# Two buffers for the split h2 T, transposed through two banks and partly a step ahead; triangles packed; calls reordered

## The edit

1. ht_hi and ht_lo get two buffers, used in turn by pair (i % 2). Room for them comes from the four triangle buffers (tl_hi, tl_lo, tg_hi, tg_lo), which now hold the 10 blocks of 128 x 128 of the upper triangle instead of 16. W_grav is split into the second ht buffer instead of tg.
2. The four transpositions of a pair go through banks 0 and 1 instead of 0 to 3. Those of the first batch (f = 0, 1) are called at the end of the step before, around gram_grav; those of the second at the head of the step.
3. The calls of all engines, and the loads, stand in another order, in start, step and last. At the start, layer 0 of the first batch now stands ahead of the triangle of W_lang.

```diff
-        tl_hi, tl_lo = sb("tl_hi", [128, NB, N], fp32r), sb("tl_lo", [128, NB, N], fp32r)
+        tl_hi, tl_lo = sb("tl_hi", [128, 10 * 128], fp32r), sb("tl_lo", [128, 10 * 128], fp32r)
...
-        ht_hi, ht_lo = sb("ht_hi", [128, NB, 2 * C], fp32r), sb("ht_lo", [128, NB, 2 * C], fp32r)
+        ht_hi, ht_lo = sb("ht_hi", [128, 2, NB, 2 * C], fp32r), sb("ht_lo", [128, 2, NB, 2 * C], fp32r)
...
-        HT_BANK = [L1_BANK[j] for j in (0, 1, 2, 3)]
+        HT_BANK = [L1_BANK[j] for j in (0, 1, 0, 1)]
...
+        TRI = (0, 4, 7, 9)
+        def tri_at(t, d, n):
+            return t[:, (TRI[d] - d) * 128 + n.start:(TRI[d] - d) * 128 + n.stop]
...
             def h2_transpose(i, f, late):
...
-                if late:
-                    pe.wait_ge(*((s_vlo, 4 * i), (s_rows, i), (s_dist, 2 * i - 1), (s_dist, 2 * i))[f])
+                if f >= CB:
+                    pe.wait_ge(s_htlo, 4 * i + f - CB + 1)
+                elif late:
+                    pe.wait_ge(s_zlo, 8 * i)
+                    pe.wait_ge(*((s_vlo, 4 * i), (s_rows, i))[f])
...
             def v_block(i, f):
...
+                elif f == 0:
+                    pe.wait_ge(s_dist, 2 * i - 1)
...
             def ht_high(i, f):
                 act.wait_ge(s_ht, 4 * i + f + 1)
                 if i == 0:
                     act.wait_ge(s_ml, 4)
-                act.wait_ge(s_v, 4 * i)
-                act.wait_ge(s_zg, 4 * i)
-                copy(ht_hi[:, :, f * 128:(f + 1) * 128],
+                elif i == 1:
+                    act.wait_ge(s_mg, 4)
+                else:
+                    act.wait_ge(s_v, 4 * i - 4)
+                    act.wait_ge(s_zg, 4 * i - 4)
+                    act.wait_ge(s_gg, 2 * i - 2)
+                copy(ht_hi[:, i % 2, :, f * 128:(f + 1) * 128],
...
             def tg_high(d):
-                act.wait_ge(s_mg, 4)
+                act.wait_ge(s_mg, d + 1)
...
             def start():                 # TensorE
-                ml_block(0)
-                ml_block(1)
                 adj_h(0, 0, 0)
                 adj_h(0, 0, 1)
                 adj_h(0, 0, 2)
                 adj_h(0, 0, 3)
                 q_row(0, 0)
+                v_to_row(0, 0)
+                ml_block(0)
+                ml_block(1)
                 ml_block(2)
-                v_to_row(0, 0)
+                total(0, 0)
                 ml_block(3)
-                wov_block(0)
-                wov_block(1)
...
             def step(i, ahead):          # TensorE, head
                 adj_h(p, 0, 0)
                 other_grav(i - 1, 0)
-                adj_h(p, 0, 1)
-                h2_transpose(i, 0, True)
-                other_grav(i - 1, 1)
-                h2_transpose(i, 1, True)
                 h2_transpose(i, 2, True)
                 h2_transpose(i, 3, True)
+                adj_h(p, 0, 1)
+                other_grav(i - 1, 1)
                 adj_h(p, 0, 2)
                 adj_h(p, 0, 3)
                 z_lang(i, 0)
...                                      # and its end
+                v_block(i, 3)
+                attend(i, p, 1, 0, True)
                 attend(i, p, 1, 1, True)
-                v_block(i, 3)
+                rows_of(i)
                 gram_grav(i, 0)
+                h2_transpose(p, 0, True)
+                h2_transpose(p, 1, True)
                 gram_grav(i, 1)
-                rows_of(i)
...
             def last():                  # TensorE, towards the end
+                rows_of(PAIRS - 1)
                 gram_grav(PAIRS - 1, 0)
-                rows_of(PAIRS - 1)
+                gram_grav(PAIRS - 1, 1)
                 other_grav(PAIRS - 1, 0)
-                gram_grav(PAIRS - 1, 1)
                 v_block(PAIRS - 1, 3)
                 other_grav(PAIRS - 1, 1)
```

More of the change, by code:

```diff
@@ L332, in start @@
                 h_low(0, 0)
+                adj_mask()
                 norm_scale(0, 0, 1)
@@ L364, in step @@
                 if ahead:
+                    norm_scale(0, p + 1, 0)
+                inverse_norm(i, 0)
+                if ahead:
                     h_low(p + 1, 0)
-                inverse_norm(i, 0)
+                inverse_norm(i, 1)
                 norm_scale(1, p, 1)
-                inverse_norm(i, 1)
             def last():
@@ L551, in start @@
                 ha_high(0, 0, 1)
-                weight_high(1, 1)
+                h_make(0, 1)
                 columns(0, 0)
-                tl_high(1)
                 ha_high(0, 0, 2)
                 v_rows(0, 0)
+                weight_high(1, 0)
+                p_high(0, 0, 0)
+                weight_high(0, 0)
+                p_high(0, 0, 1)
+                tl_high(0)
+                weight_high(3, 0)
+                tl_high(1)
                 ha_high(0, 0, 3)
-                p_high(0, 0, 0)
@@ L570, in start @@
                 ha_high(0, 1, 1)
-                wov_high(1)
                 columns(0, 1)
-                ha_high(0, 1, 2)
+                keep_copy(0, 0)
                 v_rows(0, 1)
+                wov_high(0)
                 p_high(0, 1, 0)
                 p_high(0, 1, 1)
+                wov_high(1)
+                p_high(0, 1, 2)
+                ha_high(0, 1, 2)
+                wov_high(2)
                 ha_high(0, 1, 3)
-                p_high(0, 1, 2)
-                wov_high(2)
+                wov_high(3)
@@ L624, in start @@
                 z_high(0, 1, 0, s_zg)
+                p_high(1, 1, 1)
+                p_high(1, 1, 2)
+                half_lang(0, 1)
+                p_high(1, 1, 3)
                 ha_high(1, 1, 3)
-                p_high(1, 1, 3)
-                half_lang(0, 1)
                 z_high(0, 1, 1, s_zg)
-                keep_copy(0, 1)
+                h_make(2, 0)
                 z_high(0, 1, 2, s_zg)
-                h2_make(1, 0)
                 z_high(0, 1, 3, s_zg)
                 rz_rows(1, 1)
-                h_make(2, 0)
+                row_copy(0)
+                v_high(0, 3, False)
+                h2_make(1, 0)
+                ht_high(1, 0)
+                ht_high(1, 1)
+                h2_make(1, 1)
                 half_grav(0, 0)
-                h2_make(1, 1)
-                v_high(0, 3, False)
                 half_grav(0, 1)
@@ L641, in step @@
                 p = i + 1
[L642 to L646, removed]
                 ht_high(i, 2)
                 ht_high(i, 3)
+                ha_high(p, 0, 0)
                 exponentials(i - 1, 0)
+                ha_high(p, 0, 1)
+                k_scaled(i - 1, 0)
+                columns(p, 0)
+                v_rows(p, 0)
                 z_high(i, 0, 0, s_zl)
-                columns(p, 0)
-                k_scaled(i - 1, 0)
-                v_rows(p, 0)
+                z_high(i, 0, 1, s_zl)
+                ha_high(p, 0, 2)
+                kt_high(i - 1, 0)
+                ha_high(p, 0, 3)
+                z_high(i, 0, 2, s_zl)
                 p_high(p, 0, 0)
[L655 to L658, removed]
                 p_high(p, 0, 1)
@@ L662, in step @@
                 v_high(i, 0, True)
+                h_make(p, 1)
+                v_high(i, 1, True)
+                exponentials(i - 1, 1)
                 z_high(i, 0, 3, s_zl)
-                exponentials(i - 1, 1)
-                h_make(p, 1)
-                ha_high(p, 0, 3)
                 keep_copy(i, 0)
                 rz_rows(p, 0)
+                k_scaled(i - 1, 1)
                 ha_high(p, 1, 0)
-                v_high(i, 1, True)
-                k_scaled(i - 1, 1)
+                half_lang(i, 0)
                 kt_high(i - 1, 1)
-                half_lang(i, 0)
                 ha_high(p, 1, 1)
                 columns(p, 1)
+                v_rows(p, 1)
+                v_high(i, 2, True)
+                z_high(i, 1, 0, s_zg)
+                half_lang(i, 1)
+                p_high(p, 1, 0)
                 ha_high(p, 1, 2)
+                z_high(i, 1, 1, s_zg)
+                p_high(p, 1, 1)
+                z_high(i, 1, 2, s_zg)
                 ha_high(p, 1, 3)
-                v_high(i, 2, True)
-                v_rows(p, 1)
-                p_high(p, 1, 0)
+                p_high(p, 1, 2)
+                p_high(p, 1, 3)
+                z_high(i, 1, 3, s_zg)
+                h2_make(p, 0)
                 if ahead:
                     h_make(p + 1, 0)
[L683 to L691, removed]
                 rz_rows(p, 1)
                 v_high(i, 3, True)
-                h2_make(p, 0)
+                keep_copy(i, 1)
+                row_copy(i)
+                ht_high(p, 0)
+                ht_high(p, 1)
+                half_grav(i, 0)
                 h2_make(p, 1)
-                half_grav(i, 0)
                 half_grav(i, 1)
             def last():
-                row_copy(PAIRS - 2)
-                ht_high(PAIRS - 1, 0)
-                ht_high(PAIRS - 1, 1)
                 ht_high(PAIRS - 1, 2)
@@ L857, in v_block, with gram @@
                 for d in range(NB):
```

(129 more changed lines are left out.)

359 lines of the change are left out of this document (173 added, 186 removed).

## The program it belongs to

```python
def layer0(h):                      # h: b, c, n
    q = einsum('c,bcn->bn', wq, h); k = einsum('c,bcn->bn', wk, h)
    s = leaky_relu(q[:, None, :] + k[:, :, None], 0.01)
    agg = einsum('bcn,bmn->bcm', h, softmax(s, -1))
    return relu(einsum('oc,bcm->bom', adj, agg) + bm[None, :, None])

def layer1(h):                      # h: b, n, d
    z_l, z_g, v = h @ W_lang.T, h @ W_grav.T, h @ W_V.T
    zn  = z_l / norm(z_l)
    A_l = relu(zn @ zn.T) * not_eye
    A_g = exp(-max(sq + sq.T - 2 * z_g @ z_g.T, 0) / (2 * sigma**2)) * not_eye
    K   = w_l * rownorm(A_l * adj) + (1 - w_l) * rownorm(A_g * adj)
    return (K @ v) @ W_O.T
```

## Baseline

| | |
|---|---|
| median of 3 runs | 1152.27 us |
| the profiled execution's own time | 1152.17 us |
| its span | 1150.5 us |
| PE busy | 1119.3 us (97%), 6576 matmuls |
| PE weight loads busy | 976.6 us (85%) |
| DVE busy | 932.6 us (81%) |
| ACT busy | 591.7 us (51%) |
| POOL busy | 312.7 us (27%) |
| chain that ended last | PE 92%, DVE 6%, issue 1%, ACT 1% |
| mean granted TensorE clock | 0.997 of full speed |

### Profiler output for the unedited kernel

The page is one execution under the profiler, slowest core; times in us unless marked ns, Lnnn a source line. Parts: engine busy times, 40 slices in busy tenths (PEclk is TensorE's granted clock), DMA queues, the critical chain, the costliest instruction groups (busy, mean ns, idle before and its releaser), DMA issues.

```text
span 1150.5 us, 19783 instructions
## 1 busy us (share of the span) xinstructions
PE 1119.3 (97%) x6576; PEld 976.6 (85%) x6576; DVE 932.6 (81%) x2753; ACT 591.7 (51%) x1166; POOL 312.7 (27%) x361
## 2 busy tenths in 40 slices
PE   6999999999999999999999999999999999999996
PEld 5878888888888888888888888888888888888885
DVE  6887788888888888888888888888888888887745
ACT  6554545546545554554556455554645455464423
POOL 2332223223222332322233231323313232231201
PEclk9999999999999999999999999999999999999999
DMA  5000011010101101010110101001010010100001
GB/s 205 20 19 19 20 37 38 19 39 37 37 20 37 38 20 38 19 56 19 38 37 19 38 19 47 29 26 49 19 37 20 37 38 19 38 36 20 1 19 56
DMA packets 20661, 39.67 MB, mean 34 GB/s; under 512 B 1488, under 2 KB 2128, under 8 KB 20560
## 3 DMA queue, kind: packets, MB, share of 16 engines
q1 hardware_dynamic: 20560, 38.41, 9.7%
HBM read 21.63 MB, written 16.78 MB: 33 GB/s over the span
## 4 chain that ended last, share of the span: by engine, by line
PE 92%; DVE 6%; issue 1%; ACT 1%; DMA 0%; POOL 0%; SPq 0%; DVEq 0%; ACTq 0%
PE bank L743 28%; PE bank L745 27%; PE bank L744 27%; PE bank L749 3%; DVE ht_lo L1135 3%; PE bank L890 2%; PE bank L806 2%; PE bank L918 1%; DVE g_g L1292 1%; PE bank L825 1%; DMA p_f<-w_lang_dram 0%; DVE hab L1172 0%; DVE z_lo L1135 0%; DVE bn L1148 0%; DVE p_lo L1135 0%
## 5 line engine op out<-in xcount | busy, mean ns | idle before, releaser
L295 POOL TENSOR_TENSOR rstd<-var,minus_half 128x2 f32<-128x2 f32 x64 | 47.0, 734 | 411.5 <-DVE var L1162 411.5
L743 PE MATMUL bank<-ht_hi,z_hi 128*128 128x256 f32 x512 | 146.4, 286 | 1.0 <-DVE z_lo L1135 1.0
L744 PE MATMUL bank<-ht_lo,z_hi 128*128 128x256 f32 x512 | 144.8, 283 | 0.0
L745 PE MATMUL bank<-ht_hi,z_lo 128*128 128x256 f32 x512 | 144.7, 283 | 0.0
L383 ACT ACTIVATE z_hi<-bank 128x512 fp32r<-128x512 f32 x128 | 74.6, 596 | 125.7 <-PE bank L745 124.8
L743 PE MATMUL bank<-p_hi,ha_hi 128*128 128x512 f32 x256 | 103.8, 405 | 0.0
L743 PE MATMUL bank<-wov_hi,ht_hi 128*128 128x512 f32 x256 | 103.2, 403 | 0.0
L313 POOL TENSOR_TENSOR p_sum<-p_sum,p_f 128x512 f32<-128x512 f32 x64 | 91.6, 1431 | 36.1 <-DVE p_f L1205 31.2
L745 PE MATMUL bank<-wov_hi,ht_lo 128*128 128x512 f32 x256 | 100.4, 392 | 0.0
L744 PE MATMUL bank<-wov_lo,ht_hi 128*128 128x512 f32 x256 | 100.3, 392 | 0.0
L745 PE MATMUL bank<-p_hi,ha_lo 128*128 128x512 f32 x256 | 100.2, 391 | 0.0
(11 more groups left out here) (166 smaller groups left out, 3213.9 us busy)
## 6 DMA issues: line engine op xcount, KB each, us to landing
x_in<-x_dram SPq DMA_DIRECT2D x32, 512.0 KB, 3.7
out_dram<-keep SPq DMA_DIRECT2D x32, 512.0 KB, 2.8
p_f<-w_lang_dram SPq DMA_DIRECT2D x2, 512.0 KB, 5.1
x<-w_o_t_dram SPq DMA_DIRECT2D x2, 512.0 KB, 9.0
keep<-w_v_dram SPq DMA_DIRECT2D x2, 512.0 KB, 9.5
h<-w_grav_dram SPq DMA_DIRECT2D x2, 512.0 KB, 11.5
k_f<-adj_ext_dram SPq DMA_DIRECT2D x1, 258.0 KB, 5.8
adjz<-adj_dram SPq DMA_DIRECT2D x1, 256.0 KB, 11.3
```

Of the source, the lines that this page charges most:

```text
L295: pool.tensor_tensor(rstd[:, j], var[:, j], minus_half[:], ALU.pow).then_inc(s_rstd[layer], 1)
L743: pe.matmul(o, a_hi, b_hi, start=first, stop=False)
L744: pe.matmul(o, a_hi, b_lo, start=False, stop=False)
L745: return pe.matmul(o, a_lo, b_hi, start=False, stop=last)
```

## A guess before measuring

TensorE was taken to set the time, so only its idle time could be won: -3 (steps) - 1 (last pair) - 2 (end) + 2 (start) = -4 us from 1152.27, about 1148.3 us, range 1143 to 1155.

## Measured

Run time went down by 0.88%.

| | before | after |
|---|---|---|
| median of 6 runs, us | 1151.94 (1151.29 to 1153.20) | 1142.19 (1140.35 to 1142.41) |
| span of the profiled execution, us | 1150.5 | 1140.2 |
| PE busy, us | 1119.3 | 1112.4 |
| PE weight loads busy, us | 976.6 | 975.7 |
| DVE busy, us | 932.6 | 917.8 |

The ratio is 0.9912, with an interval of 0.9899 to 0.9925: 10 us faster, where 4 were forecast. The count of matmuls is the same, 6576.

A forecast was written before the change was run, and what follows sets the result against it.

The forecast's parts named there:

- Only TensorE's idle time can be won, and the steady state has 2.33 us of it in 666: Middle of the kernel: TensorE busy 663.67 of 666 us, no matmul removed, so at most 2.33 us of idle time to win.
- Which wait goes: Steps: z_lang's wait for ht_lo, 4.0 us in 15 waits, mostly goes through early transpositions; minus 3 us.
- The start, plus 2 us: First matmul starts 2 us later, q and v rows uncovered cost about 2 more, about 2 repaid; net plus 2.
- The end, minus 3 us: Last pair: most of the 1.67 us ht_lo wait goes, minus 1; g_g wait of 1.42 us and earlier VectorE preparations, minus 2.
- The strongest other side, a new wait each step behind the early copies on ScalarE: 14 steps: half_grav behind the early copy waits 0.5 us each, 7 us, start costs 4, near 1157 us; slower: chance 0.20.

## Review

### Why the prediction was right about the side and wrong about the size

**The main cause.** The kernel is 10 us faster because TensorE no longer stops at the head of each step. Before, the subtractions that make the low part of the transposed h2 stood four in a row on VectorE, 2.47 us, and the first product with the triangle of W_lang waited for the last of them. Now two run in the step before, under the Gram product, and the last of the other two ends at 604.99 us in the step shown, 0.35 us before the product needs it. Thirteen steps, from one call in the work of pair 2 to the same call for pair 15 in both traces, take 875.25 us instead of 884.29, 0.69 us less each. With all four transpositions, copies and subtractions put back at the head of the step (with the order and banks they had there), and two buffers and the new order kept elsewhere, a step took 68.11 us and the kernel 1155.7 us, beside 1153.4 for the kernel before: the whole gain was gone. One other order at the head alone, in the kernel before with its one buffer, made it slower: 1159.9 us.

**"Only TensorE's idle time can be won, and the steady state has 2.33 us of it in 666": this step failed.** The forecast took the recorded idle time as the bound and expected 3 us from the steps. The 13 steps gave 9.0: 3.0 of idle time and 6.0 of time recorded as busy, with 5227 matmuls in both. A matmul of 256 columns is recorded as 0.28 us long, but in a stream the next starts 0.12 us later. A stop of 0.39 us so shows as 0.23 us of idle, and one of 0.2 us between two transpositions showed only among the weight loads. The trace before held the lost time in two other places. The weight loads are idle for 0.44 and 0.21 us at these stops in every step, 8.4 us in the 13 steps. And the last 12 matmuls of adj_h (layer 0's product with adj) take 1.92 us from first start to the start of what follows, where 12 x 0.12 = 1.44 us is the pace of the stream; in the changed kernel they take 1.52.

**Which wait goes: right. What it takes: half of it.** The wait for ht_lo was named, and that two transpositions with 2.6 us of other work behind them would hide it. In the changed kernel its 15 small instances are gone. But the forecast treated the early transpositions as enough, with the second buffer as their means. The buffer is needed in this order of calls: with one buffer and the calls still ahead, ScalarE stood until the last Gram product had read it, the layer norm's output behind these copies came late, and the kernel took 1168.8 us, 69.06 us a step; with that output made ahead of the copies one buffer was not tried. And the early transpositions are not enough: put alone into the kernel before, all other calls as they were, they made it 1163.5 us. The reason is that the row of inverse norms shares a bank with them and has to move ahead, where TensorE waits for GpSimd, 5.7 us once at the start and in each step. With the changed kernel's start and end and the old order of the step around the early transpositions, a step took 68.07 us, no less than before. Moving one VectorE instruction of 0.16 us ahead, from which GpSimd makes those norms, brought it to 67.63 us and the kernel from 1152.6 to 1147.1 us. Of the remaining 0.30 us a step, 0.29 is one more stop, ahead of the row of q, for a maximum (q_top) that VectorE makes late in the old order and 0.9 us before it is needed in the new one. This is read from the two traces; no run moved it alone.

**The start, plus 2 us: wrong.** Its first half came as said. The first matmul starts 2.5 us later (12.30 instead of 9.77), and the rows of q and v stop TensorE for 0.65 and 1.21 us with nothing to cover them. But more was repaid than the 2 us allowed: up to the same call in the work of pair 2, at 147.66 us before and 147.53 after, the changed kernel is 0.1 us ahead. Between 20 and 60 us TensorE had been idle for 2.2 us and is now for less than 0.1. In the whole stretch its recorded idle time rose by 1.1 us, from 15.4 to 16.5, and its busy time fell by 1.2, from 132.25 to 131.01, so here too a part of what was won had been booked as work; which stops it was is left open. The clock repaid nothing. Before, after stops between 65 and 71 us, it averaged 0.83 between 70 and 80 us, and 21 matmuls of z_lang took 6.5 us; after, 21 of them take 4.9 us there. But the lower clock (1.2 of 2.4 GHz) has only moved: from 20 to 30 us, after the stops for q and v, it now averages 0.83, where it was 1.00 before.

**The end, minus 3 us: about a third of it came.** From the same call in the work of pair 15 on, the kernel is 1.1 us faster. The wait for ht_lo in the last pair fell from 1.67 to 1.2 us, not to nothing. That of 1.42 us for g_g is gone, as forecast. A wait of 1.8 us for the first batch's k_f stands where one of 0.9 us stood before its transposition: most of what was won at g_g is waited out there, probably because TensorE now comes to it sooner than VectorE can serve it.

**The strongest other side, a new wait each step behind the early copies on ScalarE: did not come.** ScalarE's half of the gravity matrix of the first batch (half_grav) starts at 598.83 us in a step of the changed kernel, and the transposition that needs it at 601.42, with no wait recorded.

The sum of -4 us was thus made of -3 for the steps (was -9.0), -3 for the end (was -1.1) and +2 for the start (was -0.1), -10.2 in all, and the time of 1142.2 us fell just below the range, which began at 1143.

### What to carry to other kernels

Where TensorE is busy 97% and more, don't take its idle rows as the bound of what can be won: take the distances between the starts of like matmuls, compare each call with like matmuls in an unbroken stream of the same trace, and look at the idle rows of the weight loads, which here held 8.4 of the 9.0 us. A call that moves ahead takes its producers with it. When a bank or buffer forces a call to move, follow its inputs back through every engine, down to the smallest instruction; here one of 0.16 us decided whether 0.44 us a step were won or lost.

### What the runs showed of the hardware

A stream of matmuls with fp32r operands and a new weight block for each started one every 0.12 us at 256 columns and every 0.23 us at 512, at full clock, in all eight kernels. The recorded lengths are 0.28 and 0.39 us. At the lower clock, between 71 and 74 us of the kernel before (0.83 on average from 70 to 80 us), those of 512 columns started 0.43 us apart. For the same 5227 matmuls of 13 steps, at a granted clock of 1.00, TensorE's busy time was 881.26 us with stops at the head of each step and 875.25 without: 6 us of stops were booked as work.
